# A language-model layer on one core: three entries of the attention's slot table set one slot later

**Profiler page.** One profiled execution on the slowest core, in us unless ns is written; L12 is line 12 of the kernel. 1 busy time (PEld: TensorE's weight loads), 2 busy tenths in 40 slices (PEclk: granted clock), 3 DMA queues, 4 the chain that ended last, 5 costly groups with the idle time before them and its releaser, 6 DMA issues. The chain is left out here.

```text
span 1133.3 us, 23916 instructions
## 1 busy us (share of the span) xinstructions
PE 854.7 (75%) x8914; PEld 612.9 (54%) x8915; DVE 659.6 (58%) x1111; ACT 532.4 (47%) x1142; POOL 576.3 (51%) x540
## 2 busy tenths in 40 slices
PE   2367688888888888888888887670019999999980
PEld 1134546656665655666566565460007777777760
DVE  5566484686767568566756754469603444444434
ACT  2125565665665565556566656565503232332320
POOL 6116464776776587577667756556841111111110
PEclk9678898999999999999999999855559999999995
DMA  4332226622312231131123112034921111111106
GB/s 158 106 93 87 62 61 169 169 62 62 95 58 56 76 94 48 48 95 62 53 75 94 48 48 104 2 108 160 330 79 31 39 42 42 37 46 37 42 24 227
DMA packets 71730, 94.24 MB, mean 83 GB/s; under 512 B 6784, under 2 KB 61312, under 8 KB 71392
## 3 DMA queue, kind: packets, MB, share of 16 engines
q1 hardware_dynamic: 65360, 79.57, 23.8%
q0 software_dynamic: 4176, 11.43, 2.8%
q10 hardware_dynamic: 2112, 2.10, 0.5%
HBM read 59.67 MB, written 33.33 MB: 82 GB/s over the span
## 5 line engine op out<-in xcount | busy, mean ns | idle before, releaser
L376 POOL TENSOR_TENSOR probs<-p,probs 128x512 f16<-128x512 f32 (+3 forms) x384 | 374.6, 995 | 210.7 <-ACT probs L426 209.5
L425 ACT ACTIVATE p<-st 128x512 f32<-128x512 f32 (+3 forms) x384 | 191.4, 499 | 238.3 <-PE st L559 167.4
L690 DVE TENSOR_REDUCE mx<-pair 128x2 f32<-128x1024 f32 (+1 forms) x192 | 181.7, 956 | 128.5 <-PE pair L537 121.0
L426 ACT ACTIVATE probs<-st 128x512 f16<-128x512 f32 (+3 forms) x384 | 192.2, 500 | 0.0
L1130 POOL DMA_INDIRECT choice_y<-y_sb,store_index x39 | 37.4, 959 | 230.6 <-DVE y_sb L1206 230.6
L554 PE MATMUL st<-stack 128*128 128x512 f16 (+3 forms) x384 | 128.8, 336 | 24.5 <-ACT probs L426 22.2
L574 PEld LDWEIGHTS ctx<-v,probs 128*128 128x128 f16 x3456 | 124.7, 99 | 21.6 <-issue 5.1
L574 PE MATMUL ctx<-v,probs 128*128 128x65 f16 x3456 | 134.1, 195 | 2.4 <-DVE v L684 0.7
L534 PE MATMUL pair<-stack 128*128 128x512 f16 (+3 forms) x384 | 105.0, 337 | 37.6 <-DMA stack<-qk_rows 12.3
L556 PE MATMUL st<-aug 65*128 65x512 f16 (+3 forms) x384 | 129.8, 338 | 0.0
L1160 ACT ACTIVATE hT<-bank 128x512 f16<-128x512 f32 x78 | 34.0, 487 | 140.2 <-PE bank L1263 140.2
(11 more groups left out here) (143 smaller groups left out, 1425.5 us busy)
## 6 DMA issues: line engine op xcount, KB each, us to landing
qk_rows<-high SPq DMA_DIRECT2D x32, 256.0 KB, 2.5
qk_rows<-low SPq DMA_DIRECT2D x32, 256.0 KB, 2.5
stack<-qk_rows SPq DMA_DIRECT2D x32, 256.0 KB, 3.5
stack<-qk_rows SPq DMA_DIRECT2D x64, 128.0 KB, 3.4
aug<-qk_rows SPq DMA_DIRECT2D x32, 256.0 KB, 4.0
w_in<-gate SPq DMA_DIRECT2D x8, 704.0 KB, 5.1
w_in<-up SPq DMA_DIRECT2D x8, 704.0 KB, 5.0
w_in<-down SPq DMA_DIRECT2D x8, 640.0 KB, 5.6
```

The lines of the kernel that those rows point to most:

```text
L376: nc.gpsimd.tensor_tensor(p16[1][:, s // NPC, c:c + w], p32[:, s % RING, 0:w], p16[0][:, s // NPC, c:c + w], ALU.subtract).then_inc(plo_do ...
L425: nc.scalar.activation(p32[:, s % RING, 0:w], st_ps[s % 2][:, 0:w], ACT.Exp)
L426: nc.scalar.activation(p16[0][:, s // NPC, c:c + w], st_ps[s % 2][:, 0:w], ACT.Exp).then_inc(st_free, 1)
L690: nc.vector.reduce_max(mx[:, hf, :].rearrange("p (h q) -> p h q", h=2)[:, :, qt], pair_ps[PAIR["max", n, i] % 2][:, :, 0:w], AX.X).then_in ...
```

**Timings so far.**

| what | before |
|---|---|
| time, median of 3 runs (lowest to highest) | 1131.26 us (1130.24 to 1132.24) |
| the profiled execution: its time, its span | 1135.25 us, 1133.3 us |
| busy in the span: TensorE, VectorE, GpSimd, ScalarE | 854.7, 659.6, 576.3, 532.4 us |
| 423 to 462 us, about one unit: the same four | 33.66, 26.95, 27.88, 23.25 of 39 us |
| granted TensorE clock in that stretch, as a share of full speed | 0.96 |

**Task.**

```python
def reference(x, W, wqkv, wo, router_w, gate_w, up_w, down_w):   # B, S, DM = 2, 1024, 256
    h = jnp.take(W, x, axis=0)
    h = h + attention(layernorm(h), wqkv, wo)    # 16 heads of 64
    h = h + moe(layernorm(h), router_w, gate_w, up_w, down_w)    # 8 experts of 704, top 2
    return h

def attention(x, wqkv, wo):
    qkv = jnp.einsum('bsh,hf->bsf', x, wqkv).reshape(b, s, 3, H, D)
    q, k, v = qkv[:, :, 0], qkv[:, :, 1], qkv[:, :, 2]
    q, k = rope(q, pos) / sqrt(D), rope(k, pos)
    logits = jnp.einsum('bqhd,bkhd->bhqk', q, k)
    probs = softmax(logits + causal, axis=-1)
    ctx = jnp.einsum('bhqk,bkhd->bqhd', probs, v).reshape(b, s, H * D)
    return jnp.einsum('bsf,fh->bsh', ctx, wo)
```

**Change tried.** The transposition of the row of maxima and the copy of that row go from slot -6 to -5 (TensorE, ScalarE); the two output matmul groups go from slots 26 and 31 to 27 and 32 (TensorE), and their additions to h from 27 and 32 to 28 and 33 (VectorE). The slot before an addition still holds its matmuls, and the order in which the pairs of banks are taken follows the table: an output now comes behind the piece of maxima of its slot (slot 3 and slot 8 of the next unit), where it stood ahead of it. In slot 19 the transposition now stands ahead of the projection of the values. Nothing is computed otherwise.

```diff
-NEGATE_AT, ROWS_AT = -7, -6
+NEGATE_AT, ROWS_AT = -7, -5
...
-OUTPUT_AT, ADD_AT = {26: 0, 31: 1}, {27: 0, 32: 1}
+OUTPUT_AT, ADD_AT = {27: 0, 32: 1}, {28: 0, 33: 1}
```

**Outcome.** The kernel with the change takes 1100.39 us in the median (1095.19 to 1102.10, 4 runs) against 1131.41 us (1130.24 to 1132.24, 4 runs).

A forecast was written before the change was run, and what follows sets the result against it. TensorE was taken to set the attention's pace; 7 to 10 us from the row's wait and about 6 us from the outputs' wait gave about 14 us, so 1117 us was predicted, range 1102 to 1129 us.

The forecast's parts named there:

- TensorE sets the pace: Attention: TensorE is busy 33.66 of a unit's 39 us, other engines less; the two touched waits total 58.5 us, the ceiling.
- the row of maxima: Wait at the transposition: scores of slot 18 run in the gap; 0.45 to 0.65 us a unit, 7 to 10 us.
- ScalarE would get its piece of scores some 2 us sooner: Behind the transposition: slot 18's two score matmuls leave the following chain's head, so ScalarE gets its piece some 2 us sooner.
- the second output: Outputs: the 0.60 us wait stays under another name; scores come about 1.3 us earlier, taking away ScalarE's idle 1.05 us.
- of the 24.9 us I take a quarter, about 6 us: TensorE's wait for the context's low half ahead of the outputs, 24.9 us in all: about 6 us of it won.
- The slowdown named as the strongest argument against: Slots 3 and 8: tighter bank turnover makes TensorE wait for VectorE, 0.5 us at 32 outputs; about 1138 us; slower 0.07.

**Why the prediction was right in kind and wrong in size.**

**The main cause.** The kernel is 31 us faster mainly because the first of a unit's two output groups no longer makes TensorE wait for the low half of the context. With this one group and its addition put a slot later alone, the kernel took 1105.53 us, 0.9762 of the time of before; the whole change is 0.9723. In the kernel before, TensorE stood idle 0.99 us ahead of that group while 24 matmuls of probabilities by values, which needed none of it, stood behind it in the same slot, and the scores and maxima of the next slot behind those. One slot later all of these run first, and the unit is 1.16 us shorter. Of the 29 us of that kernel (1134.68 us beside it) about 16 x 1.16 = 19 us, an estimate, are shorter units, and the other 10 us go with falls of TensorE's clock to half, of which its trace has one in eleven units for seven at 1.63 us each. This split is read from the traces; the same kernel with its wait for the row filled was not run, and the addition, which must follow its output, was not moved by itself.

**Right: TensorE sets the pace, and ready work moved into its waits shortens the kernel.** A unit at full clock went from 38.60 to 36.84 us, with the same work in it.

**Right: the row of maxima.** The prediction let the scores of slot 18 run in the wait and put this at 0.45 to 0.65 us a unit, 7 to 10 us. The wait fell from 1.97 to 1.53 us and the projection behind it came 0.43 us sooner. With this move alone the kernel took 1124.36 us, 0.9920 of before, of which about 7 us are the shorter units (16 x 0.43) and the rest the clock. That ScalarE would get its piece of scores some 2 us sooner was too much: against the transposition, its exponentials of that piece begin 1.05 us sooner (0.26 us ahead of it for 0.79 us behind it), as ScalarE had other work in the wait.

**Right: the second output.** The prediction said that here the wait stays and only gets another name. It did: 0.60 us ahead of the output became 0.65 us ahead of the scores, which wait for ScalarE's exponentials. Moving this output as well as the first took 8.5 us off the one wait and added 9.1 us to the other, and shortened the unit by 0.17 us. That the scores would come 1.3 us sooner and ScalarE's idle of 1.05 us would go came true as well (1.28 us, and no idle), and was worth no more than that.

**Wrong: "of the 24.9 us I take a quarter, about 6 us".** This is the step that failed: the prediction's term for the wait of both outputs for the context's low half. It took the second output, in slot 7, as the pattern for both. The first, in slot 2, has the larger share of the wait, and ready work behind it, while slot 7 has none. The two outputs together are worth 38.60 - 37.27 = 1.33 us a unit, about 21 us over 16 units, not 6. With 21 us in its place and the 7 us of the row, the sum would have been 28 us, or 1103 us; the 3 us from there to the measured 1100.39 us are of the size of the clock's share, which follows.

**Left out: the clock.** The prediction's sum had no term for TensorE's granted clock and gave no reason for that, though the stretch of one unit that it was told of already stood at 0.96. In the trace of before, the clock fell to its half level behind the wait for the row in seven of eleven units, in the middle of a busy attention, and each such unit took 40.23 instead of 38.60 us. With seven unused matmuls in that wait, and nothing moved, none of the eleven had a fall, and the kernel took 1122.66 us, 0.9904 of before. With the wait filled in the changed kernel too, it took 0.9668 of before. So the shorter units are worth 0.9904 - 0.9668 = 0.0236, or 27 us, and of the whole 0.0277 about 0.004, some 5 us, is left for fewer falls of the clock; the intervals are about 0.003 wide to either side, so this last share is no more than a size. The page "TensorE: Matmul & The Clock Gate" of the Trainium skill, in Part 1, says that a clock gate passes all or half of the pulses, by how busy the array has lately been, with the low rate as the default. The runs agree that it goes by how busy TensorE was: unused matmuls in the wait kept the clock at 1.00 in three stretches where the idle wait had left 1.00, 0.73 and 0.70.

**The slowdown named as the strongest argument against did not come.** It was that the turn of the bank pairs, one slot tighter, makes TensorE wait for VectorE's reductions with 0.5 us at each output. TensorE's waits of pieces of maxima for an addition to h were 4.6 us in all (14 times, 0.3 us at most), where before they were 4.6 us for a reduction (14 times, 0.3 us at most).

**What to carry to other kernels.**

A wait ahead of a group is worth what stands ready behind it in its engine's own order: read, for each place where the wait occurs, what the next instructions need, before taking one place as the pattern for all. If the next work is bound to another engine at the same moment, the wait only changes its name; if it is ready, the wait is won in full, as the 0.99 us ahead of the first output were here. Where TensorE waits once in each round of a busy stage, look at the granted clock just behind that wait, since the loss may go on after it.

**What the runs showed of the hardware that was not expected.**

An idle of 1.97 us in a stage in which TensorE is otherwise busy was followed by a fall to half the clock in seven of eleven units, at 1.63 us each, and filling 1.5 us of it with unused matmuls made the kernel 1% faster.

The same idle of 1.97 us was followed by a fall in only two of eleven units with both outputs moved, and in one of eleven with the first alone; 1.53 us were followed by one in four of eleven with the row alone moved, and in one of eleven in the profiled execution of the whole change. So the length of the idle alone does not decide. What does was not isolated, and stays open.
